# Half of the self attentions' key heads stacked by transfers

### What is the reference?

```python
Q = (q_in @ qw + qb).reshape(Bq, Lq, H, DH)      # H = 16, DH = 8
K = (k_in @ kw + kb).reshape(Bq, Lk, H, DH)
V = (v_in @ vw + vb).reshape(Bq, Lk, H, DH)
scores = jnp.einsum('bqhd,bkhd->bhqk', Q, K) / np.sqrt(DH).astype(np.float32)
attn = jax.nn.softmax(scores, axis=-1)
out = jnp.einsum('bhqk,bkhd->bqhd', attn, V).reshape(Bq, Lq, D)
return out @ ow + ob
```

### Which lines change?

The projection rows of all self attentions (and of the cross queries) are ordered by groups of four heads, so that a group's rows are 32 neighbouring partitions. Key heads 8 to 15 are no longer picked. SyncE copies each part of groups 2 and 3 into the first 24 rows of their stacks (six transfers), and in the attention's block copies these rows to the two other row blocks (two transfers). TensorE waits for these ahead of unit 2 of the attention.

```diff
-BY_DIM = np.array([(h, d) for d in range(HD) for h in range(HEADS)])
 BY_GROUP = np.array([(GROUP * g + j, d) for g in range(GROUPS) for d in range(HD) for j in range(GROUP)])
...
-    carried = SemaphoreSet(nc, "carried", 10)
+    carried = SemaphoreSet(nc, "carried", 12)
+    self_terms, self_copies = carried.take(2)
...
                 for i in range(3):
-                    dve.tensor_copy(select[:, :, 8 * i:8 * i + 8], ident16[:, :].rearrange("p (d h) -> p h d", h=HEADS))
-                dve.tensor_copy(select_one[:, :, 16:24], ident16[:, :].rearrange("p (d h) -> p h d", h=HEADS))
+                    dve.tensor_copy(select[:, :, 8 * i:8 * i + 8].rearrange("p (g j) d -> p g j d", g=GROUPS),
+                                    ident16[:, :].rearrange("p (g d j) -> p g j d", g=GROUPS, d=HD))
+                dve.tensor_copy(select_one[:, :, 16:24].rearrange("p (g j) d -> p g j d", g=GROUPS),
+                                ident16[:, :].rearrange("p (g d j) -> p g j d", g=GROUPS, d=HD))
...
         if tokens_only:
-            picks += [(k_tokens, self_k, jobs, h) for h in range(HEADS)]
+            picks += [(k_tokens, self_k, jobs, h) for h in range(HEADS // 2)]
...
-                if not tokens_only:
+                if tokens_only:
+                    sp.wait_ge(lo_done, jobs)
+                    for g in range(GROUPS // 2, GROUPS):
+                        for i in range(3):
+                            sp.dma_start(k_tokens[8 * i:8 * i + 8, GROUP * g:GROUP * g + GROUP, :],
+                                         self_k[32 * g:32 * g + 32, i, :]).then_inc(self_terms, 16)
+                else:
                     for u in range(1, slots_filled):
...
                     for u in range(1, 4):
                         copy_key_parts(sp, u, 4)
+                else:
+                    late = k_tokens[:, HEADS // 2:HEADS, :]
+                    sp.wait_ge(self_terms, 96)
+                    for j in (1, 2):
+                        sp.dma_start(late[PART_ROWS * j:PART_ROWS * j + 24, :, :], late[0:24, :, :]).then_inc(self_copies, 16)
                 for u in range(units):
                     rows_out(u)
...
+                    if not cross and u == 2 and c == 0:
+                        pe.wait_ge(self_copies, 32)
...
-        "1sq": heads(L1("sa_qw"), BY_DIM), "1sk": heads(L1("sa_kw"), BY_DIM), "1sv": L1("sa_vw"), "1so": L1("sa_ow"),
+        "1sq": heads(L1("sa_qw"), BY_GROUP), "1sk": heads(L1("sa_kw"), BY_GROUP), "1sv": L1("sa_vw"), "1so": L1("sa_ow"),
```

More of the change, by code:

```diff
@@ L2048, in pack @@
         "0router": _rows(L0("router_W")[:2 * D], 2),
-        "1sq": heads(L1("sa_qw"), BY_DIM), "1sk": heads(L1("sa_kw"), BY_DIM), "1sv": L1("sa_vw"), "1so": L1("sa_ow"),
-        "1cq": heads(L1("ca_qw"), BY_DIM), "1ck": heads(L1("ca_kw"), BY_GROUP), "1cv": L1("ca_vw"), "1co": L1("ca_ow"),
+        "1sq": heads(L1("sa_qw"), BY_GROUP), "1sk": heads(L1("sa_kw"), BY_GROUP), "1sv": L1("sa_vw"), "1so": L1("sa_ow"),
+        "1cq": heads(L1("ca_qw"), BY_GROUP), "1ck": heads(L1("ca_kw"), BY_GROUP), "1cv": L1("ca_vw"), "1co": L1("ca_ow"),
         "1f1": L1("ffn_w1"), "1f2": _rows(L1("ffn_w2"), 4),
-        "2sq": heads(L2("qkv_w")[:D].T, BY_DIM), "2sqr": heads(L2("qkv_w")[:D].T, BY_DIM, True),
-        "2sk": heads(L2("qkv_w")[D:2 * D].T, BY_DIM), "2skr": heads(L2("qkv_w")[D:2 * D].T, BY_DIM, True),
+        "2sq": heads(L2("qkv_w")[:D].T, BY_GROUP), "2sqr": heads(L2("qkv_w")[:D].T, BY_GROUP, True),
+        "2sk": heads(L2("qkv_w")[D:2 * D].T, BY_GROUP), "2skr": heads(L2("qkv_w")[D:2 * D].T, BY_GROUP, True),
         "2sv": L2("qkv_w")[2 * D:].T, "2so": L2("sa_out_w").T,
-        "2cq": heads(L2("q_w").T, BY_DIM), "2cqr": heads(L2("q_w").T, BY_DIM, True),
+        "2cq": heads(L2("q_w").T, BY_GROUP), "2cqr": heads(L2("q_w").T, BY_GROUP, True),
         "2ck": heads(L2("k_w").T, BY_GROUP), "2ckr": heads(L2("k_w").T, BY_GROUP, True),
         "2cv": L2("v_w").T, "2co": L2("ca_out_w").T, "2f1": L2("ffn_w1").T, "2f2": _rows(L2("ffn_w2").T, 4),
-        "3sq": heads(L3("w_qkv")[:, :D], BY_DIM), "3sk": heads(L3("w_qkv")[:, D:2 * D], BY_DIM), "3sv": L3("w_qkv")[:, 2 * D:],
-        "3so": L3("w_so"), "3cq": heads(L3("w_q"), BY_DIM), "3ck": heads(L3("w_kv")[:, :D], BY_GROUP), "3cv": L3("w_kv")[:, D:],
+        "3sq": heads(L3("w_qkv")[:, :D], BY_GROUP), "3sk": heads(L3("w_qkv")[:, D:2 * D], BY_GROUP), "3sv": L3("w_qkv")[:, 2 * D:],
+        "3so": L3("w_so"), "3cq": heads(L3("w_q"), BY_GROUP), "3ck": heads(L3("w_kv")[:, :D], BY_GROUP), "3cv": L3("w_kv")[:, D:],
         "3co": L3("w_co"), "3f1": L3("w_m1"), "3f2": _rows(L3("w_m2"), 4),
@@ L2083, in pack @@
         "0e2": cols(L0("e_b2")), "1g1": cols(L1("ln1_g")), "1b1": cols(L1("ln1_b")), "1g2": cols(L1("ln2_g")),
-        "1b2": cols(L1("ln2_b")), "1sq": cols(heads(L1("sa_qb"), BY_DIM)), "1sk": cols(heads(L1("sa_kb"), BY_DIM)),
-        "1sv": cols(L1("sa_vb")), "1so": cols(L1("sa_ob")), "1cq": cols(heads(L1("ca_qb"), BY_DIM)),
+        "1b2": cols(L1("ln2_b")), "1sq": cols(heads(L1("sa_qb"), BY_GROUP)), "1sk": cols(heads(L1("sa_kb"), BY_GROUP)),
+        "1sv": cols(L1("sa_vb")), "1so": cols(L1("sa_ob")), "1cq": cols(heads(L1("ca_qb"), BY_GROUP)),
         "1ck": cols(heads(L1("ca_kb"), BY_GROUP)), "1cv": cols(L1("ca_vb")), "1co": cols(L1("ca_ob")), "1f1": cols(L1("ffn_b1")),
         "1f2": cols(L1("ffn_b2")), "2f1": cols(L2("ffn_b1")), "2f2": cols(L2("ffn_b2")),
-        "3sq": cols(heads(qkv_b[:D], BY_DIM)), "3sk": cols(heads(qkv_b[D:2 * D], BY_DIM)), "3sv": cols(qkv_b[2 * D:]),
-        "3so": cols(L3("b_so")), "3cq": cols(heads(L3("b_q"), BY_DIM)), "3ck": cols(heads(kv_b[:D], BY_GROUP)), "3cv": cols(kv_b[D:]),
+        "3sq": cols(heads(qkv_b[:D], BY_GROUP)), "3sk": cols(heads(qkv_b[D:2 * D], BY_GROUP)), "3sv": cols(qkv_b[2 * D:]),
+        "3so": cols(L3("b_so")), "3cq": cols(heads(L3("b_q"), BY_GROUP)), "3ck": cols(heads(kv_b[:D], BY_GROUP)), "3cv": cols(kv_b[D:]),
         "3co": cols(L3("b_co")), "3f1": cols(L3("b_m1")), "3f2": cols(L3("b_m2")),
@@ L2105, in pack @@
     rope = tables(BY_GROUP, np.arange(CTX))
-    const = np.concatenate([np.eye(P, dtype=np.float32), tables(BY_DIM, np.roll(np.arange(TOK), -SHIFT))], 1)
+    const = np.concatenate([np.eye(P, dtype=np.float32), tables(BY_GROUP, np.roll(np.arange(TOK), -SHIFT))], 1)
     pairs = BATCHES // PAIR
```

### What did one profiled run look like?

How to read it: one execution, slowest core, us unless ns; L and a number is a source line. 1 busy time by engine, 2 the same in 40 slices (tenths; PEclk the granted TensorE clock), 3 DMA queues, 4 the chain that set the end, 5 groups by cost and what they waited for, 6 DMA issues and landing times. The chain is left out here.

```text
span 2403.6 us, 40177 instructions
## 1 busy us (share of the span) xinstructions
PE 2033.8 (85%) x14750; PEld 939.8 (39%) x14750; DVE 1576.3 (66%) x4767; ACT 1309.9 (54%) x2668; POOL 137.1 (6%) x131
## 2 busy tenths in 40 slices
PE   7987999787998867889778879987889988688887
PEld 5533344443444422333344424443434434233333
DVE  5255875466772569999533658845577715799995
ACT  1334477442775535888413436763537655268784
POOL 1003000031000100000000120000300002000000
PEclk9878899896998767999879879997979988679888
DMA  3001220002210020110010031100022000101100
GB/s 155 1 1 29 51 48 2 28 17 47 39 26 1 7 42 6 27 32 17 2 38 0 1 60 33 35 2 28 17 47 48 17 1 18 31 17 22 27 17 6
DMA packets 14333, 62.68 MB, mean 26 GB/s; under 512 B 5665, under 2 KB 5793, under 8 KB 11041
## 3 DMA queue, kind: packets, MB, share of 16 engines
q1 hardware_dynamic: 14112, 59.86, 11.8%
HBM read 14.47 MB, written 0.52 MB: 6 GB/s over the span
## 5 line engine op out<-in xcount | busy, mean ns | idle before, releaser
L1001 DVE TENSOR_REDUCE maxima<-ps 128x1 f32<-128x801 f32 (+3 forms) x656 | 583.3, 920 | 145.7 <-PE ps L854 98.8
L1133 ACT ACTIVATE shared<-ps 128x512 f32<-128x512 f32 (+1 forms) x960 | 521.3, 597 | 214.9 <-PE ps L901 212.9
L1359 DVE MAX8 ctx<-ps 128x8 f32<-128x100 f32 (+1 forms) x2048 | 379.6, 250 | 27.2 <-PE ps L1254 26.5
L1487 ACT ACTIVATE shared<-ps 128x512 f32<-128x512 f32 (+1 forms) x416 | 247.3, 601 | 67.4 <-PE ps L1290 50.3
L920 PE MATMUL ps<-shared,values 128*32 128x256 f32 (+1 forms) x3328 | 269.4, 396 | 0.0
L1254 PE MATMUL ps<-k_room,q_stack 96*128 96x400 bf16 (+1 forms) x512 | 181.9, 381 | 80.3 <-DVE ctx L1359 78.2
L901 PE MATMUL ps<-q_stack,k_room 99*128 99x256 bf16 (+1 forms) x1504 | 241.6, 284 | 1.9 <-ACT shared L1133 1.3
L854 PE MATMUL ps<-k_room,q_stack 96*128 96x512 bf16 (+2 forms) x768 | 214.1, 372 | 21.9 <-DVE maxima L1001 13.4
L1474 ACT ACTIVATE shared<-ps 128x512 bf16<-128x512 f32 (+1 forms) x344 | 206.0, 599 | 35.2 <-PE ps L1281 34.8
L901 PEld LDWEIGHTS ps<-q_stack,k_room 99*128 99x128 bf16 (+1 forms) x1504 | 115.1, 101 | 181.2 <-ACT shared L1133 110.7
L1281 PE MATMUL ps<-q_stack,k_room 99*128 99x256 bf16 (+1 forms) x832 | 172.2, 293 | 7.3 <-DVE shared L1436 6.9
(11 more groups left out here) (253 smaller groups left out, 2694.5 us busy)
## 6 DMA issues: line engine op xcount, KB each, us to landing
k_room<-k_room SPq DMA_DIRECT2D x80, 300.2 KB
k_room<-k_parts SPq DMA_DIRECT2D x120, 100.1 KB
weights<-in_weights SPq DMA_DIRECT2D x1, 5187.0 KB, 17.4
shared<-shared SPq DMA_DIRECT2D x16, 300.2 KB
ctx<-in_ctx SPq DMA_DIRECT2D x2, 1601.0 KB, 6.9
shared<-in_rope SPq DMA_DIRECT2D x2, 1601.0 KB, 6.6
q_stack<-neg_rows SPq DMA_DIRECT2D x192, 3.0 KB
shared<-k_parts SPq DMA_DIRECT2D x24, 100.1 KB
```

What stands on the lines that cost most here:

```text
L1001: dve.tensor_reduce(dst, src, AX.X, ALU.max).then_inc(max_done, 1)
L1133: e = act.activation(probs[n % 4][0:rows, 2 * hp:2 * hp + 2, :], src, ACT.Exp, scale=SCALE)
L1359: m = dve.max(candidates[:, u % 2, r, at:at + 8], ps[:, n % 3, k:QUARTERS[quarter][1]:pieces])
L1487: act.activation(probs[n % 4][0:rows, 2 * hp:2 * hp + 2, :], src, ACT.Exp, scale=SCALE) \
```

### What were the times without the change?

| | |
|---|---|
| time, median of 3 (range) | 2396.84 us (2396.52 to 2397.12) |
| the profiled execution's own time | 2405.59 us |
| its span | 2403.6 us |
| TensorE busy | 2033.8 us (85%) |
| VectorE busy | 1576.3 us (66%) |
| ScalarE busy | 1309.9 us (54%) |
| mean granted TensorE clock | 0.865 |
| share of the transfers' dynamic queue | 11.8% of 16 engines |

### What did the forecast say?

The prediction took TensorE's key picks to set the pace of the self projections: 2396.8 us before, less 32 us of picks, plus 5 us of copy waits, row transfers and clock shifts, gave 2370 us, range 2360 to 2383.

### What happened to the run time?

Run time went down by 1.1%.

| | before | after |
|---|---|---|
| time, first sitting: median (lowest to highest) | 2396.98 us (2396.52 to 2402.35), 4 runs | 2372.49 us (2365.72 to 2379.81), 4 runs |
| ratio, 95% interval | | 0.9893 (0.9855 to 0.9932) |
| time, a later sitting, side by side | 2401.46 us (2397.91 to 2410.84), 7 runs | 2366.00 us (2362.20 to 2371.23), 4 runs |
| ratio, 95% interval | | 0.9859 (0.9829 to 0.9889) |
| profiled execution (span) | 2405.59 us (2403.6 us) | 2367.57 us (2365.6 us) |

What follows compares the result with a forecast made beforehand.

Steps and rivals of the forecast that it cites:

- two terms of the sum, 5 us together: Added to the forecast: 3 us of waiting for copies in two windowed attentions, 2 us for row transfers and low-clock shifts.
- The picks set the pace of the self projections: In six self projections, TensorE's 144 gapless key picks take 10.62 us; eight fewer heads save 5.3 us each, 32 us overall.
- The six small transfers land before the shortened projection ends: In a self projection, SyncE's six transfers land after some 9 us, at 156, before the end at about 157.7.
- The copies take 5 to 6 us: At the attention's start, two copies with landing; plain attentions ask after 6.7 us, windowed after 3.8, waiting 1 to 2 us.
- the term of 3 us: Waiting for the copies over the two windowed attentions, 1 to 2 us expected in each.
- The rows behind the copies and shifts of the low clock cost 2 us more: Row transfers queued behind the copies, and low-clock shifts, may add 2 us to the whole time.
- The strongest way to the other side: Small transfers 7 us per three, copies 9 us: keys late, windowed stages 2 us later, six stages lose 1 us each; 2403 us; slower: 0.02.

### Why was the prediction right, and where it was not?

The forecast was 2370 us (2360 to 2383); the medians were 2372.49 and 2366.00 us. That the two sittings fall to either side of it, within 4 us, owes something to luck: two terms of the sum, 5 us together, were not as forecast, and the change's own runs spread over 18 us. Point by point:

- **The picks set the pace of the self projections, so leaving out 8 of 16 key heads takes 5.3 us off each and 32 us off the whole.** Right, and this is the main cause. The picks went from 10.62 us for 144 matmuls to 5.40 us for 72, 5.22 us less; six times that is 31.3 us of the 24.5 and 35.5 us measured in two sittings. Four of the six projections became 5.1 to 5.3 us shorter; one lost 5.4, and one 8.3 us, of which 3 us are a low clock that this pass had before (0.80 against 0.88 in the other pass). That it is the picks and neither the new order of the rows nor the transfers is shown from both sides: with the rows reordered and all 16 heads picked the kernel took 2403.22 us beside 2402.22 us of the kernel before, and with neither picks nor transfers (part of the keys left stale) 2369.85 us, against 2366.00 us of the change in the same sitting.
- **The six small transfers land before the shortened projection ends.** Right: SyncE could issue the copies that need them 0.05 us after TensorE's start in the attention.
- **The copies take 5 to 6 us, are hidden in the plain attentions and cost 1 to 2 us in the windowed ones, 3 us in all.** The mechanism was right, its size was not: they took 4.43 us, no plain attention waited, and the two windowed ones waited 1.1 us together. Even that did not reach the end of the stage's opening: from TensorE's start to the first scores for the exponentials it is 7.08 us before (804.73 to 811.81) and 7.09 us after (790.29 to 797.38). The wait fell into the time in which TensorE would next have stood waiting for the maxima: that next wait fell from 1.20 to 0.33 us. So the term of 3 us was 0. With the wait moved to the attention's start the same transfers cost 18.8 us of waiting, and the kernel took 2392.62 us.
- **The rows behind the copies and shifts of the low clock cost 2 us more.** This is the step that failed, for it took the clock as one small loss. With all picks and the transfers beside them the kernel took 2401.67 us, against 2402.22 us of the kernel before, so the queue cost nothing that can be measured. The clock is not a loss of 2 us but goes with shifts of single stages by up to 3 us either way: layer 1's and 2's self attentions became 1.4 and 2.3 us longer at 0.87 and 0.90 in place of 0.89 and 0.92, in the first pass with and without the transfers, while the top-16 attention, untouched, became 3 us shorter (300.01 to 297.09 us) at 0.86 in place of 0.85. Between runs of the kernel before, 20 us go with a mean clock from 0.869 to 0.861.
- **The strongest way to the other side, keys that arrive as late as before, six stages that lose 1 us each.** It did not happen; its 9 us for the copies were too long, as their 4.43 us show, and the six transfers had landed when the attention began. Its 2403 us counts the six stages at 1 us each and leaves out the 2 us that it gives to the two windowed ones.

The gain of the whole does not simply follow the number of picks left out. With only four heads by transfers the projections fell by 2.4 to 2.8 us each, but for one that had a low clock before, as half the change should have it; the time fell only from 2402.22 to 2397.38 us, at a mean clock of 0.8615 in place of 0.865, and other stages with the same instructions became longer at a lower clock (the windowed attention 53.49 us at 0.76 in place of 51.87 at 0.80). Why the clock fell there was not shown. By the product of time and mean clock the three kernels stand in order, 2078 us before, 2064 with four heads and 2045 with eight; but the product says nothing of waits: it is 2046 for the kernel in which TensorE waits for the copies at the start of each attention, and that kernel is 20 to 27 us slower than the change. So the main cause is shown, and a rest is open that the picks do not forecast: 7 us less and 4 us more than their 31.3 us in the two sittings of the change, 11 us less than half of them with four heads.

### What carries over to other kernels?

Where an engine does nothing but move data and sets the pace of its stage, count its instructions: each one handed to an idle queue is time won in that stage, if the first reader asks later than issue plus landing. Whether the whole program keeps that time is another question: half of this change won its 2.4 to 2.8 us per stage and kept 5 us in all. Give the queue the part of the data that is read last, and leave the part that is read first where it is. And where a clock wanders, compare kernels by many runs and with the mean granted clock beside the time, or by stages at the same clock; two sets of four runs put this one change at 25 and at 35 us.

### What did the runs show of the hardware?

TensorE's two clock levels fall into an otherwise fixed program in patterns, and one pass can differ from the next with the same instructions. The kernel before shows it in a single trace: layer 2's self projection and cross attention, first and second pass of the loop.

```profile
451.90:479.54 27.64, 21.72 (x217) 11.12 (x217) 19.48 (x40) 11.39 (x24) 0.62 (x1) 0.88 0.17 61
1639.70:1670.36 30.66, 24.50 (x216) 13.48 (x217) 19.58 (x40) 11.50 (x24) 0.62 (x1) 0.80 0.15 55
```

```profile
570.62:755.39 184.77, 175.75 (x1532) 73.00 (x1533) 131.76 (x184) 119.43 (x227) 0.00 (x0) 0.94 0.16 32
1761.70:1950.86 189.16, 179.97 (x1533) 73.89 (x1533) 131.74 (x184) 119.43 (x227) 0.00 (x0) 0.92 0.16 31
```

3.0 and 4.4 us between equal stages, at 0.88 against 0.80 and 0.94 against 0.92, with VectorE and ScalarE busy as long. The pattern is not bound to a pass: with all picks and the transfers beside them the first pass had the long projection (30.67 us) and the second the short one (27.64 us). Nor is it bound to a kernel: here is the windowed projection of the change, in the first sitting and in the later one.

```profile
770.15:790.29 20.14, 16.52 (x133) 7.62 (x133) 11.59 (x18) 9.97 (x20) 0.62 (x1) 0.77 0.03 11
```

```profile
767.38:785.52 18.14, 14.44 (x132) 7.19 (x133) 11.38 (x18) 10.19 (x20) 0.63 (x1) 0.91 0.04 12
```

In rows: with the wait at the attention's start, the two opening matmuls of layer 2's projection took 1.06 us a pair, after an idle stretch of TensorE of 1.38 us,

```profile
447.07 1.19 PE L643 MATMUL ps<-normed,weights 128*128 128x256 f32 x2 [1.38 <-PEq L491]
448.06 1.06 PE L645 MATMUL ps<-normed,weights 128*128 128x256 f32 x2
```

and in the change 0.59 us after the same idle stretch:

```profile
446.29 0.67 PE L643 MATMUL ps<-normed,weights 128*128 128x256 f32 x2 [1.38 <-PEq L491]
446.80 0.59 PE L645 MATMUL ps<-normed,weights 128*128 128x256 f32 x2
```

The granted clock over these rows is 0.50 in the first and 1.00 in the second, TensorE's lower level of 1.2 GHz and its upper one of 2.4; the projection took 25.56 and 22.41 us. The Trainium skill, "TensorE: Matmul & The Clock Gate", section "HAM oscillation — how this bites in real kernels", describes a wait that sends TensorE to the lower clock, so that the work behind the wait starts slow. The kernel with 18.8 us of added waiting agrees in its mean, a median of 0.8545 against 0.862 and 0.864 of the change's two sittings, and in the windowed attention behind that wait, 0.74 against 0.83. It does not everywhere: layer 2's self attention kept 0.90 behind its wait. That the idle time just ahead does not decide alone is what the two fences above show.
